# Graph layer on one core: the turning and projecting products on 64 columns and 64 rows

**Profile.** How to read it: one execution, slowest core, us unless ns; L and a number is a source line. 1 busy time by engine, 2 the same in 40 slices (tenths; PEclk the granted TensorE clock), 3 DMA queues, 4 the chain that set the end, 5 groups by cost and what they waited for, 6 DMA issues and landing times.

```text
span 964.5 us, 31372 instructions
## 1 busy us (share of the span) xinstructions
PE 873.6 (91%) x8553; PEld 773.1 (80%) x8554; DVE 787.6 (82%) x2588; ACT 533.9 (55%) x1415; POOL 660.4 (68%) x679
## 2 busy tenths in 40 slices
PE   3459999999999999999899299999999999999988
PEld 1459999999999999899777288888787787777764
DVE  7458898988888888887666879999999999998861
ACT  3336565655565655555415566666666666666641
POOL 8277777777777777777620477777777777777750
PEclk9669999999999999999979689999999999999997
DMA  5545555555555545554200122222222222222211
GB/s 107 158 107 116 121 118 116 118 119 118 116 119 115 114 109 119 117 118 107 51 1 17 29 44 49 46 46 43 45 45 44 44 45 45 43 46 44 41 23 33
DMA packets 149281, 73.65 MB, mean 76 GB/s; under 512 B 109441, under 2 KB 137553, under 8 KB 149241
## 3 DMA queue, kind: packets, MB, share of 16 engines
q1 hardware_dynamic: 127961, 40.37, 19.1%
q0 software_dynamic: 21280, 32.80, 15.9%
HBM read 68.91 MB, written 4.14 MB: 76 GB/s over the span
## 4 chain that ended last, share of the span: by engine, by line
POOL 37%; PE 30%; issue 15%; DVE 11%; DMA 2%; ACT 2%; DVEq 1%; POOLq 1%; SPq 1%; ACTq 0%
POOL kv L531 37%; PE ps_spare L688 9%; PE ps_edge L646 4%; PE ps_sum L755 4%; DVE acc L1517 3%; DVE ff_space L1462 2%; PE ps_edge L843 1%; DVE columns L1462 1%; PE ps_sum L661 1%; PE ps_spare L717 1%; DVEq L1508 1%; DVE ff_space L1297 1%; DVE prod L1551 1%; PE ps_spare L705 1%; PE ps_sum L771 1%
## 5 line engine op out<-in xcount | busy, mean ns | idle before, releaser
L531 POOL DMA_INDIRECT kv<-kv_table,idx x338 | 332.3, 983 | 120.6 <-issue 98.2
L531 POOL DMA_INDIRECT kv<-h_table,idx x312 | 298.4, 956 | 125.5 <-issue 93.9
L843 PE MATMUL ps_edge<-kv_sb,ff_space 125*128 125x192 bf16 x1300 | 118.3, 249 | 17.3 <-ACT kv_sb L1104 10.7
L843 PEld LDWEIGHTS ps_edge<-kv_sb,ff_space 125*128 125x128 bf16 x1300 | 109.9, 99 | 28.7 <-issue 11.7
L1123 ACT ACTIVATE apart<-iota_w,minus_rel 128x128 bf16<-128x128 f32 x416 | 131.2, 386 | 0.0
L1517 DVE TENSOR_TENSOR acc<-acc,ps_sum 64x128 f32 x416 | 118.7, 285 | 14.8 <-PE ps_sum L867 1.3
L843 PE MATMUL ps_edge<-kv_sb,columns 125*128 125x192 bf16 x1300 | 115.9, 246 | 7.0 <-DVE columns L1462 7.0
L843 PEld LDWEIGHTS ps_edge<-kv_sb,columns 125*128 125x128 bf16 x1300 | 108.0, 98 | 17.3 <-DVE columns L1462 11.4
L646 PE MATMUL ps_edge<-qwin,spread 128*128 128x64 f32 x832 | 107.8, 273 | 14.6 <-DMA qwin<-q_table 14.3
L1147 ACT ACTIVATE vals<-prod 128x256 f32<-128x256 f32 x104 | 43.3, 417 | 134.0 <-DVE prod L1551 134.0
L646 PEld LDWEIGHTS ps_edge<-qwin,spread 128*128 128x128 f32 x832 | 101.8, 193 | 17.3 <-issue 14.6
(11 more groups left out here) (243 smaller groups left out, 1445.1 us busy)
## 6 DMA issues: line engine op xcount, KB each, us to landing
drow<-rel_table SPq DMA_DIRECT2D x104, 128.0 KB
qwin<-q_table SPq DMA_DIRECT2D x416, 32.0 KB
ea<-in_eaT SPq DMA_DIRECT2D x416, 16.0 KB
kv<-kv_table,idx POOLq DMA_INDIRECT x338
kv<-h_table,idx POOLq DMA_INDIRECT x312
idx<-in_srcg SPq DMA_DIRECT2D x208, 2.0 KB
out<-h_sb SPq DMA_DIRECT2D x6, 125.0 KB
kv_table<-kv_sb SPq DMA_DIRECT2D x1, 728.0 KB
```

The source lines that it names most:

```text
L531: pool.indirect_dma_start(out=kv[b][:, j, 0:width], out_offset=None, in_=table, in_offset=bass.IndirectOffsetOnAxis(ap=idx[b][:, j:j + 1], ...
L843: last = nc.tensor.matmul(bank[:, 0:PIECES3 * D], hot[b // BATCH][:, t, (b % BATCH) * P:(b % BATCH + 1) * P], h_pieces[:, t, :, :].rearran ...
```

**Starting point.**

| | before |
|---|---|
| time, median of 3 runs | 966.7 us (965.63 to 970.05) |
| time of the profiled execution, its span | 966.98 us, 964.5 us |
| TensorE matmuls busy | 873.6 us (91%) |
| TensorE weight loads busy (beside the matmuls) | 773.1 us (80%) |
| VectorE, ScalarE, GpSimd busy | 787.6, 533.9, 660.4 us |
| projecting passes (line 717), 150 to 450 us | 114 of 293 ns each, weight load 191 ns |
| turning products (line 705), 150 to 450 us | 171 of 219 ns each, weight load 98 ns |

**Reference program.**

```python
xn = _layernorm(x, ln1_g, ln1_b)
Q = (xn @ w_q).reshape(N, H, HD)
K = (xn @ w_k).reshape(N, H, HD)
V = (xn @ w_v).reshape(N, H, HD)
alpha = (Q[row] * K[col]).sum(-1) / np.sqrt(HD)
a_exp = jnp.exp(alpha)
denom = jax.ops.segment_sum(a_exp, row, num_segments=N)
a = a_exp / (denom[row] + 1e-16)
m = V[col] * a[:, :, None]
out = jax.ops.segment_sum(m, row, num_segments=N).reshape(N, DIM)
x = x + out @ w_o
```

**Modification.** The tensors of the weights, of the turned rows and of the picked pieces lose their padding, and the products take the parts that hold data: in `turn` a stationary of 128 rows by 64 columns, in `project` a contraction over 64 rows. Three memsets at the kernel's start, which wrote the zeros, go. The number of products and the 128 columns that each streams are as before.

```diff
--- before.py
+++ after.py
@@ -169,8 +169,7 @@
         eps2_col = sb("eps2_col", [P, 1])
         zeros = sb("zeros", [P, D])
         zeros_b = zeros[:, :].bitcast(BF16)
-        wqkv_wide = sb("wqkv_wide", [P, 3 * D])
-        wqkv_sb = wqkv_wide[0:D, :]
+        wqkv_sb = sb("wqkv_sb", [D, 3 * D])
         wo_sb = sb("wo_sb", [D, D])
         ff1w_sb = sb("ff1w_sb", [D, FF])
         ff2w_sb = sb("ff2w_sb", [P, 2, D])
@@ -204,9 +203,8 @@
         x1_space = sb("x1_space", [P, NT, D])
         x1_sb = x1_space[0:NP, :, :]
         x1_flat = x1_space[:, :, :].rearrange("p t d -> p (t d)")
-        turned_sb = x1_flat[:, 0:P]
-        picked_wide = x1_flat[:, P:2 * P].bitcast(BF16)
-        picked_sb = picked_wide[:, 0:PIECES3 * D]
+        turned_sb = x1_flat[0:D, 0:P]
+        picked_sb = x1_flat[:, P:P + PIECES3 * D // 2].bitcast(BF16)
         away_own = [x1_flat[0:NP, (2 + n) * 2 * P:(3 + n) * 2 * P].bitcast(BF16)[:, 0:len(OWN0) * P] for n in range(2)]
 
         hb_sb = x1_sb
@@ -257,7 +255,7 @@
         src_rows = [ps_spare[0], ps_node[1]]
         src_rows_own = ps_node[1][0:NP, 0:len(OWN0) * P]
         picked_ps = ps_spare[0][:, 0:PIECES3 * D]
-        turned_ps = ps_spare[1][:, 0:P]
+        turned_ps = ps_spare[1][0:D, 0:P]
         projected_ps = ps_spare[1][:, P:2 * P]
 
 
@@ -702,7 +700,7 @@
                 if not (first and below == 0):
                     pe.wait_ge(turned_kept, below)
                 for k in range(PIECES3):
-                    ins = nc.tensor.matmul(turned_ps, picked_wide[:, k * D:(k + 2) * D], ident_b[:, :],
+                    ins = nc.tensor.matmul(turned_ps, picked_sb[:, k * D:(k + 1) * D], ident_b[:, :],
                                            start=(k == 0), stop=(k == PIECES3 - 1))
                 ins.then_inc(turned, 1)
 
@@ -714,7 +712,7 @@
                 pe.wait_ge(turned_kept, below + 1)
                 if not (first and below == 0):
                     pe.wait_ge(own_kept, below)
-                nc.tensor.matmul(projected_ps, turned_sb, wqkv_wide[:, D:3 * D], start=True, stop=True
+                nc.tensor.matmul(projected_ps, turned_sb, wqkv_sb[:, D:3 * D], start=True, stop=True
                                  ).then_inc(projected, 1)
 
             def edges0(r, first, last_round):
@@ -990,7 +988,7 @@
                 act.wait_ge(turned, below + 1)
                 if not (first and below == 0):
                     act.wait_ge(projected, below)
-                nc.scalar.activation(turned_sb[0:D, :], turned_ps[0:D, :], ACT.Identity, bias=cols_sb[:, 1:2], scale=cols_sb[:, 0:1]
+                nc.scalar.activation(turned_sb, turned_ps, ACT.Identity, bias=cols_sb[:, 1:2], scale=cols_sb[:, 0:1]
                                      ).then_inc(turned_kept, 1)
 
             def keep_projected(r, b, first, last):
@@ -1171,9 +1169,6 @@
                 dve.wait_ge(dve_chain, done[0])
 
             nc.vector.memset(weT_sb[:, :], 0.0).then_inc(blocks_cleared, 1)
-            nc.vector.memset(wqkv_wide[D:P, :], 0.0)
-            nc.vector.memset(turned_sb[D:P, :], 0.0)
-            nc.vector.memset(picked_wide[:, PIECES3 * D:], 0.0)
             nc.vector.memset(eps_col[:, :], EPS)
             nc.vector.memset(eps2_col[:, :], EPS * EPS)
             nc.vector.memset(zeros[:, :], 0.0)
```

**Effect.** Change in run time: +1.8%.

The changed kernel takes 984.22 us (median of 4 runs, 983.52 to 986.87) against 968.38 us before on the same footing (median of 4): a ratio of 1.0175, 95% interval 1.014 to 1.0211, or 13.6 to 20.4 us more. The span of the profiled execution went from 964.5 to 982.9 us.

What follows compares the result with a forecast made beforehand. TensorE was taken to bound the first edge stage; 3 changes x 0.10 us x 78 tiles is 23 us (33 at 0.14), taken as 24: 966.7 + 24 = 991 us, range 977 to 1004.

Steps and rivals of the forecast that it cites:

- the streams of the products cost the same and give nothing back: Turning and projecting products in the first edge stage still stream 128 columns each, so no time is expected back.
- The price of one change: Each change of the array's used shape costs TensorE an estimated 0.10 to 0.14 us, read off the second edge stage.
- The 0.14: Cost in us of leaving the second edge stage's eight narrow products: they take 0.58, against 0.44 if pairs run side by side.
- the next weights aren't loaded behind the running product: Reason given for the 0.10 to 0.14 us that a change of the array's used shape costs TensorE.
- Three changes per own tile: Picking to projecting, projecting to turning, turning to clearing; over 78 tiles 23 us at 0.10 each, 33 at 0.14.
- TensorE sets the pace through the stage: In the first edge stage TensorE, busy 100.00 of 100 us, is the pace, so its loss reaches the end almost in full.
- a little may vanish in gaps: Small allowance, with no size of its own, for first edge stage TensorE cost not showing; 24 us was taken.
- The chance of 0.06 that the kernel gets faster: Chance given to the whole kernel being faster after the change, beside 0.12 for within half a per cent and 0.82 slower.

**Why the prediction was right in size, and what was wrong in it.**

The main cause of the 16 to 17 us is TensorE's changes of shape. After the change a group's products alternate between 64 rows or columns and more than 64, and at each alternation the load of the next weights no longer begins ahead of its product, as it does between wide products: 0.10 to 0.16 us each, 10 times in four groups, some 32 us in all (31.8 us between the two kernels in which some gathers are left out so that TensorE alone sets the pace; their first edge stages took 396.3 and 428.1 us). With 68 rows and columns instead of 64 the kernel took 967.8 us, as before the change. With nothing made narrower, but the narrow turning products moved behind the clearing of the sums' bank, which raises the 10 alternations to 12, the changed kernel took 992.4 us, 8.2 more. Of the 32 us about 14 don't show, because before the change GpSimd's gathers decided when the stage ended: with 10 gathers instead of 13 in four groups the unchanged kernel's stage ended at 467.9 us instead of 481.8, 13.9 us earlier (2.3 of them by an earlier start), and its time fell by 15.5 us. The rest, 481.8 to 500.1 us, is the loss of 18.3 us in the profiled executions.

- That the streams of the products cost the same and give nothing back: right. With 68 columns or rows, where no change of shape is paid, turning took 0.17 and projecting 0.25 us, as with 128.
- The price of one change, 0.10 to 0.14 us, read off the second edge stage, where 64-column sums stand between wide products: right, with 0.10 to 0.16 measured. The 0.14 assumed that pairs of these sums run side by side, and the trace of the kernel before shows them in pairs: from 704.78 us on they start two at a time, within 0.01 us of each other (line 867 writes their results by turns to rows 0 to 63 and 64 to 127 of the bank), the four pairs 0.16, 0.11 and 0.11 us apart, where single products of the same stream take 0.11 us each in the first stage (0.87 us for eight). From the last pair to the wide product behind it (705.36) it is 0.20 us, 0.09 more than a pair takes; the other 0.05 of the 0.14 lie between the first two pairs. Also right was the reason given, that the next weights aren't loaded behind the running product: at each change the load begins with the product or at most 0.01 us ahead of it (0.05 to 0.22 us ahead between wide products, where it waits for no data), and clearing, untouched by the change, rose from 0.21 to 0.34 us.
- Three changes per own tile (one whose rows TensorE makes itself), 234 in all: mis-counted. The products of one tile are issued in three different groups, and one group in four has a projection without turning behind it, another turning without a projection ahead. Read along the order of issue it is 10 per four groups, 260 in all. With that and the prices as measured the sum is 32 to 34 us, not 24.
- That TensorE sets the pace through the stage, so that what it loses "should reach the end almost in full", and only "a little may vanish in gaps": this step failed. It rested on a busy share of 100.00 of 100 us at 250 to 350 us, against 86 of VectorE and 77 of GpSimd, and on a piece of the chain of waits that ended at 256 us. The same chain a few microseconds on goes over to VectorE and then to the gathers, and at 400 to 450 us it is 75.8% gathers and 25.4% the gaps ahead of them, mostly 0.30 us each. About 14 us vanished, not a little. GpSimd's 77% were no slack: it began a gather every 1.29 us throughout, and what isn't busy is mostly these gaps. Nor could TensorE's share tell it: ends of matmuls are modelled and overlap (three turning products count as 0.33 us busy in the timeline, and the next product starts 0.17 us after the first of them), and at 350 to 450 us TensorE counts as busy for 97.59 of 100 us while the chain is that of the gathers.
- The forecast of 991 us against 984.2 came near by luck, because these two errors lay on opposite sides: 8 us too little cost, and about 14 us of hiding left out.
- The chance of 0.06 that the kernel gets faster: no run showed a saving from narrower turning or projecting products. Their pieces of the chain grew (0.17 to 0.28 and 0.25 to 0.41 us), and the bf16 load of 64 columns takes 109 ns in the records against 98 for 128 columns.

**What to carry to other kernels.**

On a TensorE that issues many short products, don't let neighbours in the order of issue go back and forth between 64 and more rows or columns: zero padding to 68 or 128 cost nothing here (967.8 and 968.4 us), each crossing between 64 and more 0.10 to 0.16 us. Where narrow products are wanted, count the crossings along the order of issue, not per tile of work. Before counting an engine's loss as the kernel's, read the chain of waits over the whole stage, not in one piece, and look at how long the other engines need for their part of it, with the gaps between their instructions counted in (0.30 us ahead of most gathers here, beside 0.94 for the gather). Where two are within 3%, as here (396.3 us of stage at TensorE's pace with fewer gathers, 407.9 with all of them), the first part of a loss may not show: about 14 of 32 us here.

**What the runs showed of the hardware.**

A product's own cost rises by what stood before it: the clearing product, 68 columns by 512 streamed, took 0.21 or 0.22 us behind wide products and 0.33 to 0.34 behind narrow ones. Both ways of narrowing cost: going from wide products to 64 of 128 rows added 0.16 us where a picking stood ahead, to 64 of 128 columns 0.11, and coming back 0.10 to 0.15. Going from one to the other (projection to turning) cost 0.11 us, no less than going to 64 columns from 128 (0.28 against 0.17 us in both). Four more rows and columns, 68, took all of it away (0.25, 0.17 and 0.22 us for projecting, turning and clearing, 967.8 us in all). What lies between 64 and 68, or what shapes below 64 do, wasn't tried.
